# Sort columns spread over the front and the key tiles, key diagonals from squares, two key products on VectorE

**Trace summary.** One profiled execution on the slowest core, in us unless ns is written; L12 is line 12 of the kernel. 1 busy time (PEld: TensorE's weight loads), 2 busy tenths in 40 slices (PEclk: granted clock), 3 DMA queues, 4 the chain that ended last, 5 costly groups with the idle time before them and its releaser, 6 DMA issues.

```text
span 1635.0 us, 25734 instructions
## 1 busy us (share of the span) xinstructions
PE 1179.9 (72%) x6968; PEld 774.2 (47%) x6969; DVE 991.0 (61%) x2318; ACT 391.4 (24%) x1035; POOL 1046.0 (64%) x1165
## 2 busy tenths in 40 slices
PE   3989778787875467767676677776788279999910
PEld 2656423232332334444444344443477279999900
DVE  4995499999997345445554445454535833334356
ACT  1546300000000122222232222222233023333312
POOL 3697688999899666666666666666400247765526
PEclk9999877878787587778788788787899589999965
DMA  5001100000001444444444444444456122222283
GB/s 146 28 26 37 30 1 0 0 0 0 0 1 34 128 128 127 124 121 125 129 120 125 130 125 147 152 136 143 88 180 220 35 94 70 69 72 71 65 218 105
DMA packets 57119, 145.11 MB, mean 89 GB/s; under 512 B 11117, under 2 KB 24909, under 8 KB 56944
## 3 DMA queue, kind: packets, MB, share of 16 engines
q0 software_dynamic: 33488, 101.80, 21.6%
q1 hardware_dynamic: 23584, 42.74, 8.9%
HBM read 124.91 MB, written 19.59 MB: 88 GB/s over the span
## 4 chain that ended last, share of the span: by engine, by line
PE 45%; DVE 20%; another core or an unknown queue 12%; issue 9%; DVEq 4%; POOL 3%; DMA 3%; ACT 2%; SPq 1%; POOLq 0%; ACTq 0%
PE bank L1728 8%; PE bank L1974 7%; PE bank L1985 7%; DVE big L1138 4%; DVE big L1139 3%; DVE node_buf L1223 3%; PE bank L1674 3%; PE bank L1692 2%; POOL big L624 2%; PE bank L1781 2%; PE bank L1685 2%; PE bank L1633 2%; PE bank L1888 2%; PE bank L1789 1%
## 5 line engine op out<-in xcount | busy, mean ns | idle before, releaser
L707 POOL DMA_INDIRECT big<-msg_rows,big x416 | 415.3, 998 | 227.0 <-issue 106.3
L1223 DVE TENSOR_TENSOR node_buf<-node_buf,bank 125x256 f32 x416 | 174.6, 420 | 320.2 <-remote 145.1
L1728 PE MATMUL bank<-big 128*128 128x256 bf16 x1248 | 218.5, 324 | 69.0 <-DVE node_buf L1223 53.1
L684 POOL TENSOR_TENSOR big<-big 125x512 f32<-125x512 f32 x200 | 234.1, 1202 | 28.0 <-PE bank L1692 27.9
L1138 DVE TENSOR_SCALAR big<-bank,big 125x416 bf16<-125x416 f16 x400 | 199.8, 499 | 40.7 <-PE bank L1674 40.7
L1728 PEld LDWEIGHTS bank<-big 128*128 128x128 bf16 x1248 | 131.7, 114 | 146.3 <-DVE node_buf L1223 74.5
L1674 PE MATMUL bank<-big 125*128 125x416 bf16 x400 | 129.7, 384 | 73.5 <-DVE big L1139 69.2
L900 ACT ACTIVATE big<-bank 128x500 f32<-128x500 f32 (+1 forms) x208 | 108.7, 571 | 225.6 <-remote 148.1
L1139 DVE TENSOR_SCALAR big<-bank,big 125x128 f16<-125x128 f16 x400 | 140.3, 351 | 0.0
L1674 PEld LDWEIGHTS bank<-big 125*128 125x128 f16 x400 | 40.9, 103 | 176.3 <-DVE big L1139 161.6
L994 ACT ACTIVATE mid<-bank,const 128x128 f32<-128x128 f32 x256 | 73.0, 368 | 208.4 <-PE bank L1974 195.1
(11 more groups left out here) (297 smaller groups left out, 2135.9 us busy)
## 6 DMA issues: line engine op xcount, KB each, us to landing
big<-L_ffn_w SPq DMA_DIRECT2D x32, 512.0 KB
big<-msg_rows,big POOLq DMA_INDIRECT x416
big<-moe_rows SPq DMA_DIRECT2D x10, 560.0 KB
msg_rows<-big SPq DMA_DIRECT2D x25, 187.5 KB
xn_rows<-mid POOLq DMA_DIRECT2D x5, 625.0 KB, 6.1
x_buf<-x SPq DMA_DIRECT2D x5, 560.0 KB
big<-xn_rows SPq DMA_DIRECT2D x5, 560.0 KB
out<-big SPq DMA_DIRECT2D x5, 560.0 KB
```

The costliest lines, as they stand in the source:

```text
L684: pool.tensor_tensor(pairs[:, h, :].rearrange("p (d i) -> p d i", i=DH), k[:, h, 0:DH].unsqueeze(1).broadcast_to([P, 16, DH]), windows(k[: ...
L707: pool.indirect_dma_start(msgs[k], None, msg_rows, bass.IndirectOffsetOnAxis(idx_ring[:, half, k:k + 1], 0)).then_inc(msgs_in[k], 16)
L1223: dve.tensor_tensor(rows, rows, agg_ps[2 * half + j][0:P, :], ALU.add).then_inc(s.agg_add, 1)
L1728: last = mm(agg_ps[k % 4], hot_src[:, turn, k, :], msgs[slot][:, D * i:D * i + D], start=i == 0, stop=i == 2, skip_group_check=True)
```

**Starting point.**

| quantity | before |
|---|---|
| time, median of 3 runs | 1631.93 us (1631.44 to 1635.77) |
| profiled execution, its own time | 1636.71 us |
| its span in the profile | 1635.0 us |
| busy: TensorE / VectorE / ScalarE / GpSimd | 1179.9 / 991.0 / 391.4 / 1046.0 us |
| mean granted TensorE clock, share of full | 0.829 |
| sort columns on VectorE, line 1138 (400) | 499 ns mean |
| sort columns on VectorE, line 1139 (400) | 351 ns mean |
| sort columns on TensorE, line 1674 (400) | 384 ns mean |
| key products on GpSimd, line 684 (200) | 1202 ns mean, 234.1 us in all |

**Reference program.**

```python
xn = layernorm(x)
# edges: messages of a two-layer MLP, summed by the source node of each edge
msgs = mlp(xn[dst]); agg = segment_sum(msgs, src, 3125); gnn = mlp(xn + agg)
# mix: 8 heads of 32; q, k normalised and scaled
kv_mod = einsum('bhni,bhnj,bhne->bhije', kn, kn, vN)   # second order: products of key pairs
kv     = einsum('bhnd,bhne->bhde', kn, vN)
y = A * einsum('bhni,bhnj,bhije->bhne', qn, qn, kv_mod) + scale**2 * einsum('bhnd,bhde->bhne', qn, kv) + scale**4 * vsum
y = y[..., 1:] / y[..., :1]
x = x + gnn + y @ Wproj.T + bproj
x = x + ffn(layernorm(x))                              # top 2 of 16 experts, then a layernorm
```

**Modification.** The sort columns are spread anew: 112 in the last seven tiles of the front (16 each, four after each step of TensorE), and 12 with each of the key tiles 0 to 23; all key tiles now come before the decoding. The sort sums move to PSUM bank 1. GpSimd makes six of the eight key products of a tile; the two others are made on VectorE, with one operand that ScalarE has copied to PSUM. The three VectorE steps of the diagonals go: ScalarE squares the keys, TensorE multiplies the squares by the values, and two new multiplications after the stage correct the diagonals. The sum of the values, once on GpSimd, is now made by TensorE, and the bias addition moves from GpSimd's key tiles to VectorE's query stage. The norms are inverted in two parts, and the transposes of the front use one PSUM bank where they used two.

```diff
+EARLY = 112
+PER = 12
...
+        sort_ps = bank[1][:, 0:NQ]
+        key_bank = [bank[0], bank[4]]
+
+        kd_ps = [bank[5 + i][0:P, 0:96].rearrange("p (h d) -> p h d", h=2) for i in range(2)]
+        v_sum_ps = [bank[2][:, 385:386], bank[3][:, 385:386]]
...
-        def sum_tiles(eng, tile):
-
+        def key_tiles(eng, tile):
             tile(0, 0)
-            with eng.Fori(0, (T - 5) // 2) as i:
+            with eng.Fori(0, (T - 3) // 2) as i:
                 tile(i * 2 + 1, 1)
                 tile(i * 2 + 2, 0)
-            tile(T - 4, 1)
-            tile(T - 3, 0)
+            tile(T - 2, 1)
+            tile(T - 1, 0)
...
+            pool.wait_ge(s.qkv_mm, T)
+            pool.tensor_copy(sel_f, sel).then_inc(s.mix_const_ok, 1)
+
             def k_features(t, turn):
+                if turn:
+                    pool.wait_ge(s.norm_ok, 2)
                 k = kd[:, turn, :, :]
                 if not at(t, (0, 1)):
-                    pool.wait_ge(s.k_diag_ok, t - 1)
                     pool.wait_ge(s.k_row_ok, t - 1)
+                    pool.wait_ge(s.pairs_too_ok, t * 2 - 2)
                 heads = qkv[:, bass.ds(t, 1), D:2 * D].rearrange("p a (h d) -> p (a h) d", h=H)
                 by = norm[:, bass.ds(t, 1), H:2 * H].rearrange("p a h -> p (a h)").unsqueeze(2)
                 pool.tensor_tensor(k[:, :, 0:DH], heads, by.broadcast_to([P, H, DH]), ALU.mult)
                 pool.tensor_tensor(k[:, :, DH:48], heads[:, :, 0:16], by.broadcast_to([P, H, 16]), ALU.mult).then_inc(s.kd_ok, 1)
-                rows = x_sb[:, bass.ds(t, 1), :].rearrange("p a c -> p (a c)")
-                pool.tensor_tensor(rows, rows, bsum_bc, ALU.add)
-                values = qkv[:, bass.ds(t, 1), 2 * D:3 * D].rearrange("p a c -> p (a c)")
-                if at(t, (0,)):
-                    pool.tensor_copy(v_acc, values).then_inc(s.v_acc_ok, 1)
-                else:
-                    pool.wait_ge(s.v_acc_ok, t)
-                    pool.tensor_tensor(v_acc, v_acc, values, ALU.add).then_inc(s.v_acc_ok, 1)
                 pool.wait_ge(s.kd_ok, t + 1)
-                for h in range(H):
-                    if not at(t, (0,)):
+                for h in range(6):
+                    if h % 4 == 0 and not at(t, (0,)):
                         pool.wait_ge(s.head_mm, t * 2 + h // 4 - 1)
                     pool.tensor_tensor(pairs[:, h, :].rearrange("p (d i) -> p d i", i=DH),
                                        k[:, h, 0:DH].unsqueeze(1).broadcast_to([P, 16, DH]),
                                        windows(k[:, h, 1:DH + 1], 16, 1), ALU.mult).then_inc(s.pairs_ok, 1)
 
-            sum_tiles(pool, k_features)
-            k_features(T - 2, 1)
-            k_features(T - 1, 0)
+            key_tiles(pool, k_features)
...
+                    if at(t, (T - 3,)):
+                        norm_roots(0, T - G)
...
             def k_rows(t, turn):
                 act.wait_ge(s.kd_ok, t + 1)
                 if not at(t, (0, 1)):
-                    act.wait_ge(s.lin_mm, t - 1)
+                    act.wait_ge(s.pairs_too_ok, t * 2 - 2)
+                act.activation(kd_ps[turn], kd[:, turn, 6:8, :], ACT.Copy).then_inc(s.kd_ps_ok, 1)
+                if not at(t, (0, 1)):
+                    act.wait_ge(s.diag_mm, t - 1)
                 act.activation(k_v_rows[:, turn, :, 0:128].rearrange("p g (h d) -> p g h d", h=4),
                                kd[:, turn, :, 0:DH].rearrange("p (g h) d -> p g h d", g=2), ACT.Copy).then_inc(s.k_row_ok, 1)
                 if not at(t, (0, 1)):
                     act.wait_ge(s.head_mm, t * 2 - 2)
-                    act.wait_ge(s.diag_mm, t - 1)
                 act.activation(k_v_rows[:, turn, :, 128:256],
                                qkv[:, bass.ds(t, 1), 2 * D:3 * D].rearrange("p a (g c) -> p (a g) c", g=2),
                                ACT.Copy).then_inc(s.v_row_ok, 1)
 
-            sum_tiles(act, k_rows)
-            k_rows(T - 2, 1)
-            k_rows(T - 1, 0)
+            def k_squares(t, turn):
+                act.wait_ge(s.k_row_ok, t + 1)
+                if not at(t, (0,)):
+                    act.wait_ge(s.diag_mm, t)
+                act.activation(k_sq, k_v_rows[:, turn, :, 0:128], ACT.Square).then_inc(s.k_sq_ok, 1)
+
+            def k_tile(t, turn):
+                k_rows(t, turn)
+                k_squares(t, turn)
+
+            act.wait_ge(s.sort_rows_ok, 4)
+            key_tiles(act, k_tile)
+            act.wait_ge(s.selT_mm, 1)
+            act.activation(selT, bview(7, 4, 128), ACT.Copy).then_inc(s.selT_ok, 1)
...
-            def columns(i, which):
-                for c in which:
-                    hot_q, hot_d = col_hot[c % 8]
-                    col = lambda a: a[:, bass.ds(i * 16 + c, 1)]
-                    if c >= 8 or not at(i, (0,)):
-                        dve.wait_ge(s.col_mm, i * 16 + c - 7)
+            def columns(first, ring, count):
+                for c in range(count):
+                    hot_q, hot_d = col_hot[(ring + c) % 8]
+                    col = lambda a: a[:, bass.ds(first + c, 1)]
+                    if not (isinstance(first, int) and first + c < 8):
+                        dve.wait_ge(s.col_mm, first + c - 7)
                     dve.tensor_scalar(hot_q, iota_ps[0:P, :], col(slot_q), col(pow_loc), ALU.is_equal, ALU.mult)
                     dve.tensor_scalar(hot_d, iota_ps[0:P, 0:128], col(slot_r), col(val_dst), ALU.is_equal, ALU.mult).then_inc(s.col_hot_ok, 1)
 
-            columns(0, range(16))
-            columns(1, range(8))
-
-            dve.wait_ge(s.norm_root, 1)
-            step(dve.tensor_scalar(norm, norm, 1e-12, None, ALU.max))
-            step(dve.reciprocal(norm, norm))
-            dve.tensor_tensor(norm[:, :, 0:H], norm[:, :, 0:H], temp_t.unsqueeze(1).broadcast_to([P, T, H]), ALU.mult)
-            dve.tensor_scalar(norm[:, :, H:2 * H], norm[:, :, H:2 * H], SCALE2 ** 0.5, None, ALU.mult).then_inc(s.norm_ok, 1)
-
-            columns(1, range(8, 16))
-
-
-            def k_tile(t, turn):
-                k = kd[:, turn, :, 0:DH]
-                for h in range(H):
-                    if not at(t, (T - 2, T - 1)):
-                        columns(t + 2, (2 * h, 2 * h + 1))
-                    if h == 1:
-                        dve.wait_ge(s.kd_ok, t + 1)
-                        chain.add(dve.reduce_sum(k_sum, k, axis=AX.X))
-                    if h == 2:
-                        chain.wait()
-                        chain.add(dve.scalar_tensor_tensor(k_tmp, k, 2.0, k_sum.unsqueeze(2).broadcast_to([P, H, DH]),
-                                                           ALU.mult, ALU.subtract))
-                    if h == 3:
-                        chain.wait()
-                        if not at(t, (0,)):
-                            dve.wait_ge(s.diag_mm, t)
-                        dve.tensor_tensor(k_diag, k, k_tmp, ALU.mult).then_inc(s.k_diag_ok, 1)
-
-            def chained(t, turn):
-                if isinstance(t, int):
-                    k_tile(t, turn)
-                else:
-                    if turn == 1:
-                        chain.enter(t, 1, 2)
-                    k_tile(t, turn)
-                    if turn == 0:
-                        chain.n -= 2
-                        chain.leave(T - 5)
-
-            sum_tiles(dve, chained)
-
+            def norms(lo, hi, n):
+                dve.wait_ge(s.norm_root, n)
+                part = norm[:, lo:hi, :]
+                step(dve.tensor_scalar(part, part, 1e-12, None, ALU.max))
+                step(dve.reciprocal(part, part))
+                dve.tensor_tensor(part[:, :, 0:H], part[:, :, 0:H], temp_t.unsqueeze(1).broadcast_to([P, hi - lo, H]), ALU.mult)
+                dve.tensor_scalar(part[:, :, H:2 * H], part[:, :, H:2 * H], SCALE2 ** 0.5, None, ALU.mult).then_inc(s.norm_ok, 1)
+
+            columns(0, 0, EARLY - 16)
+            norms(0, T - G, 1)
+            columns(EARLY - 16, 0, 16)
             dve.wait_ge(s.sort_mm, 2)
             step(dve.tensor_copy(ends, bank[5][0:NB, 0:1]))
             dve.tensor_scalar(past_end, iota_q[0:NB, :], ends, None, ALU.is_ge).then_inc(s.sort_rows_ok, 1)
             dve.wait_ge(s.sort_mm, 3)
-            step(dve.tensor_scalar(edge_bucket, bank[5][0:1, 0:NQ], float(NB - 1), None, ALU.min))
+            dve.tensor_scalar(edge_bucket, bank[5][0:1, 0:NQ], float(NB - 1), None, ALU.min).then_inc(s.sort_rows_ok, 1)
+            dve.wait_ge(s.sort_rows_ok, 4)
+            norms(T - G, T, 2)
+
+            def pair_product(t, turn, j):
+                dve.wait_ge(s.kd_ps_ok, t + 1)
+                if not at(t, (0,)):
+                    dve.wait_ge(s.head_mm, t * 2)
+                dve.tensor_tensor(pairs[:, 6 + j, :].rearrange("p (d i) -> p d i", i=DH),
+                                  kd[:, turn, 6 + j, 0:DH].unsqueeze(1).broadcast_to([P, 16, DH]),
```

(189 more changed lines are left out.)

**After the run.** New time over old: 0.9622, so faster.

| quantity | before | after |
|---|---|---|
| time, median of 4 runs | 1631.68 us | 1569.88 us (1568.53 to 1574.06) |
| ratio to before, 95% interval | | 0.9622 (0.9596 to 0.9648) |
| profiled execution, its own time | 1636.71 us | 1570.75 us |
| its span | 1635.0 us | 1569.1 us |
| busy: TensorE / VectorE / ScalarE / GpSimd | 1179.9 / 991.0 / 391.4 / 1046.0 us | 1142.1 / 969.9 / 407.5 / 953.5 us |

The medians lie 61.8 us apart, the two profiled executions 65.9. The forecast was 1588 us in a range from 1573 to 1606, so the kernel was faster than the range allowed.

The account below looks back on a forecast made before the run. The prediction took VectorE to bound the kernel where the change acts. From 1632 us it took off 48 for earlier gathers and added 4 for the bias addition in the query stage: 1588 us, range 1573 to 1606.

Parts of the forecast that it names:

- The front was to end near 222 us: End of the front: its last seven tiles stretch from 5 us to 10.5 or 11 each, ending near 222 instead of 182.
- the key tiles were to start near 230: Start of the key stage: after sort sums and the second half of the norms, near 230 us instead of near 200.
- an earlier start of the gathers: Behind the decoding: gathers, at 521.16 us before because GpSimd finished late, start just behind the decoding, 48 us earlier.
- the length of a key tile: Key stage: 12 columns (7.9 us) and two PSUM products of about 0.69 us on VectorE; 9.7 us taken, 12.8 before.
- the charge on the query stage: Query stage: it takes over the bias addition, charged with 4 us.
- the added 0.4 us: Key tile: VectorE 9.3 us, TensorE about 9.2, GpSimd about 8.5; with three engines this close, 9.7 us was taken.
- the forecast left 8: After the key tiles: 24 tiles end at 463 us and the decoding at about 471, against 512 before.

**Why the prediction was wrong.**

Direction and main mechanism held: VectorE was the bound, and the 62 us come from the work that it no longer does, or now does earlier, before the last sort column. The front was to end near 222 us and did at 223; the key tiles were to start near 230 and VectorE began them at 232. The sum was too small by 18 us: a gain of 44 was forecast, as 48 from an earlier start of the gathers less 4 for a longer query stage, and 61.8 was measured. The step that failed is the length of a key tile. Some 10 of the 18 us lie in it, 4 in the charge on the query stage, and the other 4 behind the first gather, where no cause is shown.

**The key tile was to take 9.7 us and took 9.04.** The forecast had VectorE at 9.3, TensorE at 9.2 and GpSimd at 8.5, and added 0.4 us because three engines stood so close. Nothing was lost to that: VectorE was busy for 69.6 of 70 us. The two others weren't so close either, with 59.7 and 58.0 of the 70 us, 7.7 and 7.5 us a tile. And VectorE's own work was 9.04 us, as its two products came at a pitch of 0.60 us each: the records of successive instructions overlap, so a product costs less than its 0.67 us. Over 24 tiles this term alone is 16 us too much, some 10 of them the added 0.4 us. The start of the key tiles, 2 us later than forecast, and the stretch from the last column to the end of the decoding, 10.6 us where the forecast left 8, took a part back, and the decoding ended 10 us earlier than forecast, at 460.6 us and not 471. With one of the two products on VectorE left out the tile fell to 8.45 us, by a pitch, so neither TensorE nor GpSimd was at its limit. TensorE also got cheaper as it got fuller: in three windows of 70 us in the key tiles its granted clock was 0.81, 0.88 and 0.95, where it was 0.80 in such a window before, and a multiplication of a key product by the values took 719 ns in the mean where it took 809.

**The gathers were to start 48 us earlier and started 57.7 us earlier** (463.5 against 521.2). The 48 were 41 us by which the decoding was to end earlier, and 7 us by which the first gather was to come closer to that end. The decoding ended 51.5 us earlier (460.6 against 512.2), and the distance from there to the first gather shrank by 6 us, from 9.0 to 2.9. So the 7 us were right, and all the excess lies in the first part, that is in the key tile above. Seen from the last sort column, which comes 47.6 us earlier, the new order is worth the other 10 us: before, GpSimd was still at the eight products of the last key tile when the decoding was done, and it started its gathers 24 us behind the last column; now it waits for the decoding and starts 14 us behind. The decoding itself is 2.4 us shorter, as GpSimd's products end before it does. In a kernel with the new order, but with the columns as before, all eight products on GpSimd and the old diagonal steps done again, that distance was 13 us, and the kernel was 5 us faster than before.

**The query stage was charged with 4 us, and there is no sign of them.** From the first gather to the last edge addition the changed kernel takes 651.4 us, with 650.3 to 653.4 in four variants on one chip. The profiled execution before took 659.0, and two variants on another chip 661.0 and 658.7. The bias addition is 13 instructions of 0.42 to 0.69 us there, some 8 us of VectorE in all, and VectorE is busy for only about half of that stretch (53.9 of the 100 us from 542), so it very likely hides in the idle time. A kernel with the bias addition alone put back wasn't tried, and whether the 8 us between 651 and 659 are due to the change, to the chip or to the execution is open: the profiled execution before was itself 5 us above its median. The 4 us that neither the earlier gathers nor this charge account for lie behind the first gather, and the cause stays open.

What each part is worth was measured from the changed kernel. With all eight key products on GpSimd it took 1601.4 us (ratio 0.984): GpSimd then sets a tile of 10.1 us. With the front left unfilled it took 1604.5 us (0.986): a tile of 11.9 us with 16 columns costs more than the front saves. With the three old diagonal steps done again it took 1607.8 us (0.989). These losses of 36, 39 and 43 us add up to more than the gain, so the parts depend on each other: the two products brought work to VectorE that pays only where the steps have gone and columns have moved. All three undone together gave 1630.5 us, 5 us below the kernel before on that chip (0.997). So the main cause is shown: the last sort column, and with it the first gather, came earlier because VectorE's 41 us of idleness in the front shrank to 6, with some 7 more at the joint, its key steps of 2.3 us a tile became 1.2, and GpSimd was relieved enough to keep up. The idle time saved is some 27 us and the key work some 24, together 51 us, of which the last column gained 47.6.

That VectorE's products read one operand from PSUM mattered less than expected. With both operands in SBUF the median was 1580.8 us, 11 us behind the changed kernel by the ratios, but two of four runs were at 1570 to 1572. In the profiled one, at 1590.8, a product took 1.10 us in the median, with PSUM 0.675. The Trainium skill, "SBUF — State Buffer", section "Who interferes with whom", says that a VectorE instruction with two SBUF inputs contends with a GpSimd instruction that reads SBUF, and that one with at most one SBUF input, outside the two-port modes, does not. The traces agree: up to 1649 ns with two SBUF inputs, but 0.68 us in the five products that fell into a pause of GpSimd; never over 689 ns in the changed kernel, with one.

**What to carry to other kernels.**

Where one engine is full and its work comes in pieces that need nothing from the stage at hand, look for its idle time in the stage ahead: here 96 columns moved there were worth 39 us, although they stretched the last seven front tiles from 35 us to about 73. Price an added instruction by the pitch at which such instructions follow each other and not by its duration, and before adding time because other engines come close to the bound, work out how close they are: here 0.4 us a tile was added and none was lost. Then look at who starts first behind the last dependent piece: here 10 us lay in the engine that had to finish another tile before its first gather.

**What the runs showed of the hardware.**

VectorE instructions with two SBUF inputs were long where they ran beside GpSimd's products, and short in its pauses. A subtraction of 125x256 took 992 ns in the median in the kernel before, and 426 ns where the same step mostly fell into GpSimd's scaling or its wait. A product of 125x512 took 0.68 us in each of the five cases in which GpSimd paused, and 0.80 to 1.65 us in the other 45. GpSimd is held up as well, if more seldom: its products were up to 1637 ns long beside such instructions of VectorE, and 1268 ns in the mean between 250 and 420 us; beside products with one operand in PSUM they were up to 1304 ns long, and 1169 in the mean.

An instruction of VectorE with a single SBUF input can be slow beside GpSimd too: the last step of the decoding, 128x416 in fp32, took 1.33 us beside GpSimd's products and 0.37 us after them. GpSimd's eight products beside the decoding took 12.33 us together, where their pitch is 1.13 us elsewhere.

The kernel with SBUF products ran twice at 1570 to 1572 us and twice at 1589 to 1591 on one chip. So one program can take one of two times there; what decides between them isn't shown.
